# Graph attention with two similarity kernels: the last two groups of rows get their own order of work

### What does this kernel compute?

```python
z_l, z_g, v = x @ W_lang.T, x @ W_grav.T, x @ W_V.T
zn  = z_l / max(norm(z_l), 1e-8)
A_l = max(zn @ zn.T, 0) * not_eye                      # within each graph, 64x64
A_g = exp(-max(sq + sq.T - 2 * z_g @ z_g.T, 0) / (2 * exp(log_sigma)**2)) * not_eye
K   = sigmoid(gate) * row_stochastic(A_l * adj) + (1 - sigmoid(gate)) * row_stochastic(A_g * adj)
out = layernorm(x + (K @ v) @ W_O.T)                   # over the 512 features, eps 1e-5
```

### Which lines change?

The groups A (second to last) and B (last) and the pass behind them are written out as a program of their own, `wind_down`; the passes before keep their order. In it, two of A's u products and all four of B's stand behind B's y products, and all but A's third u product and half of its fourth come after the last inner products of B. A's four attends, B's transpositions of P and its row of norms stand between them. The layer norm of Z (the group before A) moves from the last pass to the stretch of B's u products; the statistics of B get columns of their own. The remainders of B's last three u products are taken by GpSimd from a copy that ScalarE makes in `x_in`. The normalizations of A's four tiles go to GpSimd, those of B's four tiles are shared between VectorE and ScalarE. Five matrix products whose result is not used stand before B's attends.

The diff, cut to the bank order, the stores and the second half of the new program:

```diff
@@ -215,18 +216,26 @@
+                   [(A, use) for use in USES[10:]] + [(B_, use) for use in USES[8:]])
+
+        def uses_to(i, use, winding=False):
+
+            if winding:
+                return BEFORE + len(USES) * A + WINDING.index((i, use)) + 1
             return BEFORE + len(USES) * i + USES.index(use) + 1
 
-        def bank_of(use):
-            return ring[USES.index(use) % RING]
-
-        def o_bank_of(t, tail):
-
-            return (o_bank, p_bank[0], p_bank[1], ring[0])[t] if tail else o_bank
+        def bank_of(i, use, winding=False):
+            return ring[(WINDING.index((i, use)) if winding else USES.index(use)) % RING]
+
+        O_BANKS = {A: (o_bank, p_bank[0], p_bank[1], o_bank), B_: (ring[0], p_bank[0], p_bank[1], o_bank)}
+
+        def o_bank_of(g, t, winding):
+            return O_BANKS[g][t] if winding and g in O_BANKS else o_bank
 
         def p_halves():
 
...
                     load_squares(i + 2)
-            store(G - 2)
-            store(G - 1)
+            for t in range(T):
+                sp.wait_ge(pool_normed, t + 1)
+                sp.dma_start(out_t[A, :, t, :], x_res[0][:, t, :]).then_inc(stored, DMA)
+            for t, (done, n) in enumerate(((dve_normed, 1), (dve_normed, 2), (normed, T * A + 1), (normed, T * A + 2))):
+                sp.wait_ge(done, n)
+                sp.dma_start(out_t[B_, :, t, :], x_res[1][:, t, :]).then_inc(stored, DMA)
...
+            def inverse_deviations(n, t0=0, t1=T):
+
+                pool.wait_ge(var_ready, n + 1)
+                nc.gpsimd.tensor_tensor(rstd[:, t0:t1], var_eps[:, t0:t1], neg_half[:, 0:t1 - t0],
+                                        ALU.pow).then_inc(rstd_ready, 1)
+
...
+            def normalize(t):
+
+                pool.wait_ge(shift_ready, A + 1 + t // 2)
+                nc.gpsimd.tensor_scalar(x_res[0][:, t, :], x_res[0][:, t, :], rstd[:, t:t + 1],
+                                        shift[:, t:t + 1], ALU.mult, ALU.add).then_inc(pool_normed, 1)
+
+            def last_u_lo(t):
+
+                pool.wait_ge(u_raw_done, t)
+                nc.gpsimd.tensor_tensor(u_lo[1][:, t, :], x_in[:, t, :], u_hi[1][:, t, :],
+                                        ALU.subtract).then_inc(u_lo_done, 1)
+
+            def wind_down():
+                inverse_deviations(Z - 1)
+                transposed_lo(B_, 1, 0)
+                mix(A, 0)
+                transposed_lo(B_, 1, 1)
+                transposed_lo(B_, 1, 2)
+                transposed_lo(B_, 1, 3)
+                mix(A, 1)
+                inverse_norms(A)
+                inverse_deviations(Z)
+                mix(B_, 0)
+                mix(B_, 1)
+                inverse_norms(B_)
+                last_u_lo(1)
+                last_u_lo(2)
+                inverse_deviations(A, 0, 2)
+                normalize(0)
+                last_u_lo(3)
+                normalize(1)
+                inverse_deviations(A + 1, 2, 4)
+                inverse_deviations(A + 2, T, T + 1)
+                normalize(2)
+                inverse_deviations(A + 3, T + 1, T + 2)
+                normalize(3)
+                inverse_deviations(A + 4, T + 2, T + 3)
+                inverse_deviations(A + 5, T + 3, T + 4)
+
+            each_iteration(pool, body, wind_down)
...
+            def keep_u(t):
+
+                nc.scalar.copy(x_in[:, t, :], bank_of(B_, ("u", t), True)[:]).then_inc(u_raw_done, 1)
+
+            def wind_down():
+                def of_a(*use):
+                    take_hi(A, 0, *use, winding=True)
...
+                of_b("y", GRAV, 1)
+                of_a("u", 2)
+                normalize(1, 0, Z + 1)
+                copy_p(B_, 0)
+                normalize(1, 1, Z + 1)
+                move_p(B_, 0)
+                normalize(1, 2, Z + 1)
+                copy_p(B_, 1)
+                kernel_hi(A)
+                of_a("u", 3)
+                move_p(B_, 1)
+                normalize(1, 3, Z + 1)
+                of_b("u", 0)
+                squares(A, 0, 0)
+                of_b("u", 1)
+                keep_u(1)
+                exponential(B_)
+                squares(A, 0, 1)
+                of_b("u", 2)
+                keep_u(2)
+                of_b("u", 3)
+                keep_u(3)
+                kernel_hi(B_)
+                squares(A, 0, 2)
+                squares(A, 0, 3)
+                for t in range(T):
+                    squares(B_, 1, t, T)
+                normalize(1, 2, A + 5, T)
+                normalize(1, 3, A + 6, T)
+
+            each_iteration(act, body, wind_down)
...
+            def normalize(t):
+
+                dve.wait_ge(shift_ready, A + 3 + t)
+                nc.vector.tensor_scalar(x_res[1][:, t, :], x_res[1][:, t, :], rstd[:, T + t:T + t + 1],
+                                        shift[:, T + t:T + t + 1], ALU.mult, ALU.add).then_inc(dve_normed, 1)
+
...
+            def wind_down():
+                def of_a(*use):
+                    take_lo(A, 0, *use, winding=True)
...
+                layer_variance(T * A)
+                row_sums(A, after_a)
+                row_scales(after_a)
+                layer_shift(Z + 1)
+                of_a("u", 2)
+                scale_rows(after_a)
+                add_p(B_, 0)
+                mix_kernels()
+                add_p(B_, 1)
+                kernel_lo(A)
+                of_a("u", 3)
+                add_transposed(B_, 0)
+                add_residual(A, 0, 0, winding=True)
+                add_transposed(B_, 1)
+                norms(B_)
+                of_b("u", 0)
+                spread_norms(B_)
+                add_residual(A, 0, 1, winding=True)
+                distances(B_, after_b)
+                row_sums(B_, after_b)
+                layer_variance(T * A + 2, 0, 2)
+                row_scales(after_b)
+                layer_shift(A + 1, 0, 2)
+                scale_rows(after_b)
+                mix_kernels()
+                add_residual(A, 0, 2, winding=True)
+                kernel_lo(B_)
+                add_residual(A, 0, 3, winding=True)
+                add_residual(B_, 1, 0, winding=True, at=T)
+                layer_variance(T * B_, 2, 4)
+                add_residual(B_, 1, 1, winding=True, at=T)
+                layer_shift(A + 2, 2, 4)
+                layer_variance(T * B_ + 1, T, T + 1)
+                add_residual(B_, 1, 2, winding=True, at=T)
+                layer_shift(A + 3, T, T + 1)
+                layer_variance(T * B_ + 2, T + 1, T + 2)
+                add_residual(B_, 1, 3, winding=True, at=T)
+                layer_shift(A + 4, T + 1, T + 2)
+                layer_variance(T * B_ + 3, T + 2, T + 3)
+                normalize(0)
+                layer_shift(A + 5, T + 2, T + 3)
+                layer_variance(T * B_ + 4, T + 3, T + 4)
+                normalize(1)
+                layer_shift(A + 6, T + 3, T + 4)
+
+            each_iteration(dve, body, wind_down)
...
+            def attend(g, parity, t, winding=False):
+
+                if t == 0:
+                    pe.wait_ge(kt_lo_done, g + 1)
+                if winding and g in O_BANKS:
+                    if g == A or t == 0:
+                        pe.wait_ge(ring_lo, uses_to(g, ("u", t), True))
+                    else:
+                        pe.wait_ge(u_lo_done, t)
+                    if g == A and t in (1, 2):
+                        pe.wait_ge(p_saved, PAIRS * (B_ + 1))
+                    if g == A and t == 3:
+                        pe.wait_ge(o_added, T * A + 1)
+                    if g == B_:
+                        pe.wait_ge(o_added, T * A + t + 1)
+                elif t:
+                    pe.wait_ge(o_added, T * g + t)
+                product(o_bank_of(g, t, winding)[:], three(kt_hi[:, t, :], kt_lo[:, t, :], u_hi[parity][:, t, :],
+                                                           u_lo[parity][:, t, :])).then_inc(o_ready, 1)
+
...
+            def wind_down():
+                def of_a(*use, halfway=None):
+                    fill(A, 0, *use, halfway=halfway, winding=True)
+
+                def of_b(*use):
+                    fill(B_, 1, *use, winding=True)
+
+                def last_products():
+                    inner_products(B_, 1, 2, winding=True)
+                    inner_products(B_, 1, 3, winding=True)
+                    transpose_k(A)
...
+                attend(Z, 1, 1)
+                inner_products(A, 0, 3, winding=True)
+                attend(Z, 1, 2)
+
+                of_b("y", LANG, 3)
+                transpose_p(A, 1)
+                attend(Z, 1, 3)
+                of_b("y", LANG, 0)
+                of_b("y", GRAV, 0)
+                of_b("y", GRAV, 3)
+                of_b("y", LANG, 2)
+                norms_along_rows(A)
+                of_b("y", GRAV, 2)
+                of_b("y", LANG, 1)
+                of_b("y", GRAV, 1)
+                of_a("u", 2)
+                inner_products(B_, 1, 0, winding=True)
```

(311 more changed lines are left out.)

458 lines of the change are left out of this document (189 added, 269 removed).

### Where does the old version spend its time?

The page is one execution under the profiler, slowest core; times in us unless marked ns, Lnnn a source line. Parts: engine busy times, 40 slices in busy tenths (PEclk is TensorE's granted clock), DMA queues, the critical chain, the costliest instruction groups (busy, mean ns, idle before and its releaser), DMA issues.

```text
span 585.1 us, 9010 instructions
## 1 busy us (share of the span) xinstructions
PE 564.4 (96%) x2826; PEld 477.5 (82%) x2826; DVE 433.3 (74%) x993; ACT 345.8 (59%) x677; POOL 171.6 (29%) x180
## 2 busy tenths in 40 slices
PE   8999999999999999999999999999999999999924
PEld 7888888888888888888888888888888888888812
DVE  4744778787787778787787778787787779788573
ACT  5544456656665656656665656656664755657534
POOL 1121415060522415060422415060422515060111
PEclk9999999999999999999999999999999999999966
DMA  8960707346181726445171827336092836402111
GB/s 288 191 99 1 73 0 73 144 51 156 25 131 72 108 108 72 144 49 142 30 137 72 107 108 72 143 41 141 33 140 75 97 118 68 148 1 103 42 72 72
DMA packets 152246, 54.79 MB, mean 94 GB/s; under 512 B 133796, under 2 KB 133796, under 8 KB 152228
## 3 DMA queue, kind: packets, MB, share of 16 engines
q1 hardware_dynamic: 152064, 54.54, 45.4%
q10 hardware_dynamic: 164, 0.03, 0.0%
HBM read 37.78 MB, written 16.78 MB: 93 GB/s over the span
## 4 chain that ended last, share of the span: by engine, by line
PE 96%; DVE 2%; ACT 1%; POOL 0%; issue 0%; POOLq 0%; DVEq 0%
PE ring L910 67%; PE p_banks L821 12%; PE o_bank L821 8%; PE ring L843 3%; PE turn_bank L940 2%; PE turn_bank L821 2%; PE turn_bank L954 1%; PE p_banks L849 1%; ACT x_res L480 1%; DVE x_res L746 0%; POOL rstd L376 0%; PE p_banks L815 0%; POOL rstd L363 0%; DVE k_sb L730 0%; DVE att L723 0%
## 5 line engine op out<-in xcount | busy, mean ns | idle before, releaser
L356 POOL TENSOR_TENSOR p_mix<-p_sb,p_far 64x256 f32<-64x256 f32 x64 | 46.8, 732 | 274.8 <-ACT p_far L467 272.3
L910 PE MATMUL ring<-xt_hi,tri_lo 128*128 128x512 f32 x320 | 124.6, 389 | 0.0
L910 PE MATMUL ring<-xt_hi,tri_hi 128*128 128x512 f32 x320 | 124.5, 389 | 0.0
L910 PE MATMUL ring<-xt_pair,tri_hi 128*128 128x512 f32 x320 | 124.5, 389 | 0.0
L555 DVE TENSOR_TENSOR y_both<-ring,y_both 128x512 fp32r<-128x512 f32 x128 | 86.9, 690 | 40.7 <-ACT y_both L390 34.4
L337 POOL TENSOR_TENSOR xt_pair<-xt_raw,xt_hi 128x512 fp32r<-128x512 f32 x64 | 88.9, 1400 | 57.8 <-ACT xt_hi L426 55.7
L910 PE MATMUL ring<-wvo_hi,xt_hi 128*128 128x512 f32 x256 | 102.8, 402 | 0.0
L910 PE MATMUL ring<-wvo_hi,xt_pair 128*128 128x512 f32 x256 | 100.4, 392 | 0.0
L910 PE MATMUL ring<-wvo_lo,xt_hi 128*128 128x512 f32 x256 | 100.2, 391 | 0.0
L390 ACT CAST y_both<-ring 128x512 fp32r<-128x512 f32 x128 | 73.2, 583 | 32.4 <-PE ring L910 32.1
L390 ACT CAST u_hi<-ring 128x512 fp32r<-128x512 f32 x64 | 37.4, 584 | 84.0 <-PE ring L910 84.0
(11 more groups left out here) (148 smaller groups left out, 805.9 us busy)
## 6 DMA issues: line engine op xcount, KB each, us to landing
x_in<-in_x_dram SPq DMA_DIRECT2D x64, 256.0 KB, 5.7
x_res<-in_x_dram SPq DMA_DIRECT2D x16, 1024.0 KB, 5.1
out_dram<-x_res SPq DMA_DIRECT2D x64, 256.0 KB, 2.0
x_res<-in_L_gnn_W_lang_dram SPq DMA_DIRECT2D x4, 256.0 KB, 3.9
x_in<-in_L_gnn_W_O_dram SPq DMA_DIRECT2D x4, 256.0 KB, 5.5
x_res<-in_L_gnn_W_grav_dram SPq DMA_DIRECT2D x4, 256.0 KB, 6.2
xt_raw<-in_L_gnn_W_V_dram SPq DMA_DIRECT2D x4, 256.0 KB, 6.7
mask<-in_adj_dram ACTq DMA_DIRECT2D x2, 16.0 KB, 5.5
```

The lines of the kernel that those rows point to most:

```text
L356: nc.gpsimd.tensor_tensor(p_mix[rows, pair], p_sb[rows, pair, :, :, h, :], p_far[rows, pair], ALU.add).then_inc(mix_ready, 1)
L910: done = nc.tensor.matmul(dst[:], lhs_t, rhs, start=m == 0, stop=m == len(terms) - 1)
```

### What were the times without the change?

| | |
|---|---|
| time, median of 3 runs | 587.38 us (586.95 to 587.71) |
| profiled execution: its time, its span | 586.8 us, 585.1 us |
| busy share of the span | TensorE 96%, VectorE 74%, ScalarE 59%, GpSimd 29% |
| mean granted TensorE clock | 0.983 of full speed |
| chain that ended last | TensorE 96%, VectorE 2%, ScalarE 1% |

### What was expected?

TensorE was taken to bound the kernel up to the last u product, then a chain of dependent steps. Savings of 9.2 + 0.6 + 0.4 = 10.2 us gave 577.2 us, range 574 to 581.5.

### Faster or slower?

Run time went down by 0.91%.

| | before | after |
|---|---|---|
| time, median | 587.16 us (586.67 to 587.71, 4 runs) | 581.90 us (581.56 to 582.06, 4 runs) |
| ratio | | 0.9909, 95% interval 0.9893 to 0.9924 |
| span of the profiled execution | 585.1 us | 580.3 us |
| mean granted TensorE clock | 0.983 | 0.989 |

The change takes 5.3 us off, 0.9%. That is faster, as forecast, but half of the 10.2 us and outside the range (574 to 581.5).

A forecast was written before the change was run, and what follows sets the result against it.

The forecast's parts named there:

- the 10.2 us: Whole kernel: the total saving forecast, 9.2 + 0.6 + 0.4 us, giving 577.2 us.
- The products' move shifts the whole end: Behind B's last inner products: TensorE work there grows from 7.4 to some 16.6 us, so they end earlier.
- The inner products end 9.2 us earlier: End of B's inner products: 9.2 us earlier, from one half and four whole u products, attends and transpositions behind them.
- the way to a slower kernel: Start of B: TensorE waits several us, and GpSimd's normalizations take three times its remainder; about 589 us, slower at 0.03.
- From the inner products to the remainder of k 21.2 us: Stretch from B's last inner products to the remainder of k: 21.2 us instead of 21.8, 0.6 saved.
- From the remainder of k to the end 12.0 us: Stretch from the remainder of k to the end: 12.0 us instead of 12.4, 0.4 saved.
- the attends of B at an awake clock: After the remainder of k: awake attends and shared normalizations save time, mostly taken back; 0.4 us saved in all.
- a wait for the root: Before scaling the rows of k: VectorE's shift for A waits behind two GpSimd remainders, 1.40 us per tile.

### Why was the prediction right in direction and half wrong in size?

The main cause of what was measured: four and a half u products of the last two groups, where it was two, now stand behind the last inner products and fill TensorE while the chain of dependent steps behind these runs, so that those inner products end 6.7 us earlier (52.1 instead of 58.8 us behind the first product of group A). GpSimd's share of the work, new in the change, takes a part of the gain back by holding up VectorE on that chain. Without GpSimd's share, but with the products moved, the kernel took 579.25 us, 8.0 us less than before; with it 581.9 us. So the share costs 2.65 us, and the net is 5.3 us, 587.2 to 581.9.

1. *The products' move shifts the whole end: right.* The forecast took every microsecond of TensorE work put behind the inner products as one off the time. One whole u product (2.8 us) put back ahead of them made the kernel 2.3 us slower (580.6 against 578.3 us, with GpSimd's share started late in both), with TensorE's work the same.

2. *The inner products end 9.2 us earlier: too much, it was 6.7.* The sum of moved work was sized as if TensorE went on without a gap. From A's first product to the end of the inner products it was busy without a gap for 58.8 us before, and for 50.6 of 52.1 us after. At the start of the new program the input of B is transposed among A's reads of banks, and TensorE waits 0.69 us for Z's k and 0.75 us for Z's first residual (Z is the group before A). That is nearly all of the 1.5 us of idle time; the other 1.0 us of the miss is busy time, 50.6 us where the forecast had 49.6, and its cause stays open. A wait of TensorE there, with B's transposed input squeezed in, was named in the forecast as the way to a slower kernel, but priced at nothing in the sum. With Z's k taken ahead of one transposed piece of B's input the inner products ended 0.65 us earlier and the time fell from 581.9 to 581.0 us.

3. *From the inner products to the remainder of k 21.2 us: this step failed by as much, 2.5 us, and in its mechanism; it was 23.7.* The forecast counted GpSimd's remainders only as a queue, in which a root for A waits that VectorE needs before it can scale the rows of k. That wait came, with 0.73 us. What it missed is that VectorE's own steps are held up while GpSimd takes remainders and normalizes. Three steps that take 0.29, 0.17 and 0.84 us for the group before took 1.27, 0.93 and 2.28, each ending within 0.3 us behind an instruction of GpSimd. With GpSimd's remainders and normalizations made to wait until k is written, and no work taken from any engine, they fell back to 0.29, 0.17 and 0.85, the stretch to 19.9 us and the time to 578.3 us. With only the root moved ahead in GpSimd's queue, the next step was held up instead (1.16 us for 0.16), and the time was 580.8 us: most of the cost is the holding up, not the order. The Trainium skill, "SBUF — State Buffer", section "Who interferes with whom", says that VectorE and GpSimd share a pair of ports to SBUF which one instruction holds until it ends, and that VectorE contends for it when an instruction has two inputs in SBUF and GpSimd's reads SBUF, or with operations like a tensor_scalar in its two-port modes. The trace agrees: the writing of k, the row scale and the shift have two inputs in SBUF, the 1.27 us step is a tensor_scalar (in which mode it ran no trace shows), and the residual of A, one input of which lies in PSUM, took its usual 0.69 us while GpSimd normalized. In one place it does not: where GpSimd's remainders waited for k, the row scale ran beside GpSimd's reciprocal root of two columns, which reads SBUF too, and kept its 0.17 us, so not every such pair is held up.

4. *From the remainder of k to the end 12.0 us: nearly, it was 12.4.* The forecast had the attends of B at an awake clock. But k came late, TensorE stood idle for 3.6 us ahead of its transposition, and the granted clock fell to 0.50: the transposition took 1.12 us instead of 0.44, the five unused products 2.13, ending 0.8 us after the remainder of k was there, and the first two attends about 1.28 us each instead of 0.70. The unused products, then, came too late to keep the clock, and delayed the attends. Where GpSimd waited for k, TensorE went straight from the last u product to the transposition, the clock between 560 and 570 us was 1.00, and the stretch to the end took 11.9 us, though GpSimd's work was then crowded in front of the last roots.

Points 2 and 3 together make nearly all of the difference, 2.5 us each: with GpSimd's part made to wait for k, and Z's k taken first as well, the kernel took 577.3 us, about 10 us less than before. That this is near the forecast of 577.2 is partly chance, since the forecast contained a wait for the root that this kernel no longer has, and this kernel still has the second gap at the start that the forecast lacked. What stays open: of the 2.5 us of point 2 only 0.65 us was taken away by an experiment, the second wait was read from the trace and 1.0 us has no cause shown; and the unused products were not tried without.

### What carries over to other kernels?

Work that an in-order engine can do at any time belongs behind the last step that starts the closing chain of dependent steps; its worth there can be summed from the rows, less the gaps that the new order opens. An engine that looks idle can still cost the busy one time: ahead of handing VectorE's work to GpSimd, look at which of VectorE's steps will run at the same time and where their inputs lie, and start GpSimd's part behind the critical ones. A step that is long in one group and short in the next, at the same shape, is the sign to look for in the trace.

### What did the hardware show that was not expected?

- A step of VectorE with a few columns can last until the end of the GpSimd instruction that it meets: 1.16 us instead of 0.16 for 128x2, 0.93 instead of 0.17 for 128x8, each beside a remainder of a whole tile. Overlap alone does not tell: beside GpSimd's root of 128x2 the 128x8 step kept its 0.17 us.
- It goes both ways. GpSimd's normalization of a 128x512 tile took 0.77 us beside a residual of VectorE with one input in PSUM, and 1.14 us when VectorE was scaling the rows of k, with both inputs in SBUF.
- That normalization costs GpSimd less than ScalarE (0.77 against 0.81 us) and VectorE 0.54, while GpSimd's remainder of a tile, from a copy in SBUF, takes 1.28 us and more against VectorE's 0.69 from the bank.
